# Ranking the last expert batch of an attention and mixture-of-experts kernel in two parts, with a new order of the head and of the tail

## What was changed

The last batch (20 token tiles) is ranked in two sets, of 12 and 8 token tiles, into one buffer. The second set's rows first fill what the first left free in each expert's last tile, and the rest goes into further tiles behind. The scatters go set by set; TensorE computes the second set's sums in the expert stage, at tile 4. The order of operations on VectorE and TensorE in the head is new. In the tail the pairs are loaded ahead of the three early stores, the last part of four tiles is two parts of two, and the weighted sum becomes y1 + e * y2 with one diagonal a token tile, where e is the ratio of the weights; the common factor is left to the normalisation, whose epsilon is scaled for it in a step of VectorE between the squares and the root.

```diff
@@ -55,11 +55,14 @@
 NB = len(BATCHES)
 BT = [end - first for first, end in BATCHES]
 RANKED = (NG - 1) * TG
-COUNTED = 1, 2, NG + 1
+SETS = BATCHES[:NB - 1] + ((TG + TS, NT - TG), (NT - TG, NT))
+NS = len(SETS)
+ST = [end - first for first, end in SETS]
+COUNTED = 1, 2, 4, 5
 BTURNS = [-(-(2 * n + E - 1) // STEP) for n in BT]
 FIRST = [sum(BTURNS[:r]) for r in range(NB)]
 TURNS = sum(BTURNS)
-MOST = max(BT)
+MOST = max(ST)
 ET = max(BTURNS) * STEP
 RING = 2 * TG
...
 ROWS_OUT = 2 * LAST_TOKENS + LT * P + P
 
-PARTS = tuple((k, k + ZT) for k in range(EARLY_TILES, NT, ZT))
+PARTS = tuple((k, k + ZT) for k in range(EARLY_TILES, NT - ZT, ZT)) + ((NT - ZT, NT - 2), (NT - 2, NT))
...
-        DT = E * F // P
-
-        def diag_of(at):
-            return diags[0][:, at] if at < DT else diags[1][:, at - DT + EARLY_TILES]
-
+        diag = w2[:].rearrange("p (t n) -> p t n", n=P)
         za = w13[:, 0:EARLY_TILES * D].rearrange("p (t d) -> p t d", d=D)
         stz = sb("stz", [P, NT, 6])
...
@@ -532,14 +554,11 @@
                     load(turn + 1, 1)
                 if turn < LAST:
                     store(turn, 0)
-            early_outs = EARLY_TILES // ZT
-            for k in range(early_outs):
-                store_out(k)
             sp.wait_ge(s_yo, 16 * USED)
             sp.wait_ge(s_z, EARLY_TILES)
             for n in range(len(PARTS)):
                 load_pairs(n)
-            for k in range(early_outs, len(OUTS)):
+            for k in range(len(OUTS)):
                 store_out(k)
...
+            for n in range(NS):
+                r = min(n, NB - 1)
                 pool.wait_ge(s_xgz[r], 16 * (1 if r == NB - 1 else BTURNS[r]))
-                pool.wait_ge(s_slots, 2 * r + 1)
+                pool.wait_ge(s_slots, 2 * n + 1)
                 if r == NB - 1:
-                    pool.wait_ge(s_mark1, 1)
-                for t in range(BT[r]):
-                    k = BATCHES[r][0] + t
+                    pool.wait_ge(s_mark1, n - NB + 2)
+                for k in range(*SETS[n]):
                     if k in ACT_ROWS:
                         pool.wait_ge(s_xn2, ACT_ROWS.index(k) + 1)
                     else:
                         pool.wait_ge(s_xn2v, VECTOR_ROWS.index(k) + 1)
-                    scatter(r, t, 0)
-                pool.wait_ge(s_slots, 2 * r + 2)
-                for t in range(BT[r]):
-                    scatter(r, t, 1)
+                    scatter(r, k, 0)
+                pool.wait_ge(s_slots, 2 * n + 2)
+                for k in range(*SETS[n]):
+                    scatter(r, k, 1)
 
...
@@ -905,8 +923,8 @@
 
             def late_deviations(n):
                 part = slice(*PARTS[n])
-                act.wait_ge(s_sqlate, PARTS[n][1] - EARLY_TILES)
-                nc.scalar.activation(sdz[:, part], varz[:, part], ACT.Sqrt, bias=eps[:], scale=1.0 / D).then_inc(s_sdlate, 1)
+                act.wait_ge(s_vlate, n + 1)
+                nc.scalar.activation(sdz[:, part], vz[:, part], ACT.Sqrt).then_inc(s_sdlate, 1)
 
...
 
             def slot_of(r):
-                rt_wait(r, 7)
-                V.scalar_tensor_tensor(by_expert(slot, r), wide(base[:], BT[r]), float(P), by_expert(pos2, r),
-                                       ALU.mult, ALU.add).then_inc(s_rt, 1)
+                if r == 3:
+                    dve.wait_ge(s_part, 9)
+                    V.tensor_tensor(by_expert(slot, r), placed[:].rearrange("p (e t) -> p e t", t=TG),
+                                    wide(row_first[:], TG), ALU.add).then_inc(s_rt, 1)
+                else:
+                    rt_wait(r, 7)
+                    V.scalar_tensor_tensor(by_expert(slot, r), wide(base[:], ST[r]), float(P), by_expert(pos2, r),
+                                           ALU.mult, ALU.add).then_inc(s_rt, 1)
+
+            def rows_free():
+
+                rt_wait(2, 4)
+                V.scalar_tensor_tensor(free[:], tiles[:], float(P), by_expert(inc, 2)[:, :, ST[2] - 1], ALU.mult,
+                                       ALU.subtract).then_inc(s_part, 1)
+
+            def rows_taken():
+
+                rt_wait(2, 7)
+                V.scalar_tensor_tensor(row_first[:], base[:], float(P), by_expert(inc, 2)[:, :, ST[2] - 1], ALU.mult,
+                                       ALU.add).then_inc(s_part, 1)
+
+            def more_tiles():
+
+                dve.wait_ge(s_part, 2)
+                rt_wait(3, 4)
+                V.tensor_tensor(tiles_more[:], tiles_all[:], tiles[:], ALU.subtract).then_inc(s_part, 1)
...
@@ -1339,6 +1430,33 @@
                 dve.wait_ge(s_ends, r + 1)
                 V.tensor_reduce(expert[:, 0:n], before[:, 0:n * 7].rearrange("p (j e) -> p j e", e=7), AX.X,
                                 ALU.add).then_inc(s_cols, 1)
+
+            def first_experts():
+
+                dve.wait_ge(s_ends, 3)
...
+                                cum[:, E - 1:E], float(1 - E), ALU.is_ge, ALU.mult).then_inc(s_exp, 1)
+
+            def experts_joined():
+
+                dve.wait_ge(s_exp, 3)
+                V.tensor_tensor(expert_rest[:], expert_late[:], past_first[:], ALU.add).then_inc(s_exp, 1)
+
+            def last_experts():
+
+                dve.wait_ge(s_exp, 4)
...
@@ -1415,27 +1533,29 @@
                     late_counts(slice(BT[1], TG))
                     expert_of(0)
                     columns_of(0)
-                q_filtered(f + 1)
                 running(g)
-                qk_product(f + 1)
                 rounded(g)
                 earlier_tiles(g)
                 expert_tiles(g)
-                qk_summed(f + 1)
                 earlier_rows(g)
                 tile_ends(g)
-                v_filtered(f + 1)
+                q_filtered(f + 1)
                 tile_starts(g)
                 slot_of(g)
+                qk_product(f + 1)
                 picked(g, 0)
                 inverted3(g)
                 slots_of(g, 0)
+                qk_summed(f + 1)
+                shifts3(g)
                 picked(g, 1)
-                shifts3(g)
+                if g == 0:
+                    norm3(0, 0, 1)
                 slots_of(g, 1)
+                v_filtered(f + 1)
                 largest(f + 1)
                 if g == 0:
-                    norm3(0, 0, 2)
+                    norm3(0, 1, 2)
...
@@ -1471,85 +1591,117 @@
             second_index(2)
             x1_of(2, 7)
             second_hot(2)
+            counts(2)
             first_output_weights(0)
-            counts(2)
             lead_of(2)
+            first_marks(2)
+            running(2)
+            norm3(1, 2, 3)
+            rounded(2)
+            earlier_tiles(2)
+            norm3(1, 3, 4)
+            expert_tiles(2)
+            earlier_rows(2)
             first_output_weights(1)
-            norm3(1, 2, TG)
+            tile_ends(2)
+            norm3(1, 4, 5)
+            tile_starts(2)
+            norm3(1, 5, 6)
+            slot_of(2)
+            norm3(1, 6, 7)
             inverted3(2)
+            picked(2, 0)
+            norm3(1, 7, TG)
             shifts3(2)
-            norm3(2, 0, TG)
+            slots_of(2, 0)
+            picked(2, 1)
+            norm3(2, 0, 1)
+            slots_of(2, 1)
+            norm3(2, 1, 2)
 
             scales2(3)
             y_part(3)
             x_part(3)
             highest(3)
+            x1_of(3, 0)
             is_highest(3)
+            x1_of(3, 1)
             first_places(3)
+            x1_of(3, 2)
             first_index(3)
+            x1_of(3, 3)
             first_hot(3)
-            first_marks()
+            x1_of(3, 4)
             without_first(3)
+            x1_of(3, 5)
+            hidden(0, 0)
             second_highest(3)
-            x1_of(3, 0)
+            x1_of(3, 6)
             is_second(3)
-            x1_of(3, 1)
+            x1_of(3, 7)
             second_places(3)
-            x1_of(3, 2)
+            hidden(1, 1)
             second_index(3)
-            x1_of(3, 3)
+            norm3(2, 2, 3)
             second_hot(3)
+            norm3(2, 3, 4)
             counts(3)
             lead_of(3)
-            hidden(0, 0)
-            dve.wait_ge(s_pfx, NB)
-            V.tensor_copy(last_sums[:], route_[:, 0:2 * E * BT[NB - 1]].rearrange("p (a n) -> p a n", a=2)).then_inc(s_last, 1)
-            x1_of(3, 4)
-            running(2)
-            x1_of(3, 5)
-            rounded(2)
-            earlier_tiles(2)
-            expert_tiles(2)
-            hidden(1, 1)
-            earlier_rows(2)
-            tile_ends(2)
-            x1_of(3, 7)
-            tile_starts(2)
-            slot_of(2)
-            x1_of(3, 6)
-            picked(2, 0)
             hidden(2, 2)
-            picked(2, 1)
-            slots_of(2, 0)
-            slots_of(2, 1)
+            norm3(2, 4, 6)
+            first_marks(3)
+            rows_free()
+            rows_taken()
             hidden(3, 3)
+            norm3(2, 6, TG)
             gaps(2)
+            last_variance()
+            hidden(4, 4)
```

(171 more changed lines are left out.)

106 lines of the change are left out of this document (72 added, 34 removed).

## What the kernel has to compute

```python
x = x + layernorm(attention(layernorm(x)))        # 16 heads, 64 frequencies kept, output projection
t = layernorm(x).reshape(4096, 128)
vals, idx = top_k(t @ router_w, 2)                # 8 experts
w = softmax(vals)
h = silu(t @ w1[e]) * (t @ w3[e])                 # F = 256
y = sum over the two picks of w * (h @ w2[e])
x = x + layernorm(y)
```

## The kernel as it stood

| | us |
|---|---|
| median of 3 runs | 245.35 |
| lowest, highest | 243.16, 247.01 |
| profiled execution | 243.18 |
| its span | 241.2 |
| PE busy | 224.0 (93%) |
| ACT busy | 167.7 (70%) |
| DVE busy | 153.3 (64%) |
| POOL busy | 150.6 (62%) |

### Profiler output for the unedited kernel

One profiled execution on the slowest core, in us unless ns is written; L12 is line 12 of the kernel. 1 busy time (PEld: TensorE's weight loads), 2 busy tenths in 40 slices (PEclk: granted clock), 3 DMA queues, 4 the chain that ended last, 5 costly groups with the idle time before them and its releaser, 6 DMA issues.

```text
span 241.2 us, 6022 instructions
## 1 busy us (share of the span) xinstructions
PE 224.0 (93%) x1731; PEld 188.7 (78%) x1732; DVE 153.3 (64%) x598; ACT 167.7 (70%) x617; POOL 150.6 (62%) x172
## 2 busy tenths in 40 slices
PE   8799999999959999999999399999999999999791
PEld 8677888788926776776888298988898888989691
DVE  3987477987999585555444137767675444418964
ACT  5474659997978767766677167777777777776083
POOL 8750920777772777777777777777777777771000
PEclk9999999997999999999999889999999999999998
DMA  5999998111142444434344935333333332114974
GB/s 149 334 290 423 410 442 379 63 49 56 55 142 58 142 142 137 129 117 128 107 135 49 224 76 134 104 82 107 97 87 89 104 94 90 56 50 134 301 226 146
DMA packets 41227, 37.01 MB, mean 153 GB/s; under 512 B 9347, under 2 KB 37507, under 8 KB 40822
## 3 DMA queue, kind: packets, MB, share of 16 engines
q1 hardware_dynamic: 36880, 27.84, 37.4%
q0 software_dynamic: 4320, 8.90, 11.8%
q10 hardware_dynamic: 6, 0.01, 0.0%
HBM read 18.88 MB, written 17.85 MB: 152 GB/s over the span
## 4 chain that ended last, share of the span: by engine, by line
PE 72%; DMA 9%; DVE 7%; ACT 4%; POOL 4%; issue 2%; SPq 0%; DVEq 0%; POOLq 0%
PE pair L1933 15%; PE pair L1847 9%; PE pair L1927 7%; PE pair L1840 5%; PE pair L1842 5%; PE pair L1841 5%; PE pair L1820 3%; PE pair L1685 3%; POOL xg L596 3%; PE pair L1749 3%; DMA zero<-xg 3%; PE pair L1736 3%; PE pair L1704 2%; PE pair L1792 2%; DMA yab<-yo 2%; ACT xn L896 2%
## 5 line engine op out<-in xcount | busy, mean ns | idle before, releaser
L596 POOL DMA_INDIRECT xg<-xn,slots x64 | 62.6, 978 | 34.1 <-issue 20.8
L1933 PEld LDWEIGHTS pair<-w,hidt 128*128 128x128 f32 x348 | 51.5, 192 | 20.2 <-issue 15.8
L1933 PE MATMUL pair<-w,hidt 128*128 x348 | 54.6, 280 | 0.1
L1178 DVE TENSOR_TENSOR hid<-pair,gate 128x256 f32<-128x256 f32 x87 | 36.8, 423 | 27.6 <-ACT gate L753 27.6
L639 POOL DMA_INDIRECT yo<-fill,out_rows x47 | 45.3, 963 | 14.3 <-issue 11.0
L753 ACT ACTIVATE gate<-pair 128x256 f32<-128x256 f32 x87 | 33.4, 384 | 24.5 <-PE pair L1842 14.3
L1685 PE MATMUL pair<-ones 128*128 128x128 bf16 x468 | 35.5, 225 | 1.5 <-DVE ones L927 1.1
L1173 DVE TENSOR_TENSOR xl<-pair,xh 128x128 fp32r<-128x128 f32 x60 | 17.5, 292 | 28.6 <-ACT xh L749 28.5
L1927 PE MATMUL pair<-front,hid 128*128 128x128 f32 x174 | 33.7, 276 | 0.0
L1685 PEld LDWEIGHTS pair<-ones 128*128 128x128 bf16 x468 | 32.1, 107 | 2.0 <-DVE ones L927 0.7
L844 ACT ACTIVATE hidt<-pair 128x256 f32<-128x256 f32 x87 | 33.2, 382 | 0.5
(11 more groups left out here) (205 smaller groups left out, 411.4 us busy)
## 6 DMA issues: line engine op xcount, KB each, us to landing
zero<-xg SPq DMA_DIRECT2D x22, 256.0 KB
xg<-fill SPq DMA_DIRECT2D x1, 3120.0 KB, 20.8
xg<-zero SPq DMA_DIRECT2D x5, 512.0 KB, 11.0
yg<-ye SPq DMA_DIRECT2D x10, 256.0 KB, 2.8
yab<-yo SPq DMA_DIRECT2D x5, 512.0 KB, 6.6
w<-in_w SPq DMA_DIRECT2D x1, 2048.0 KB, 13.9
out_x<-x SPq DMA_DIRECT2D x7, 256.0 KB, 2.8
x<-in_query SPq DMA_DIRECT2D x3, 512.0 KB, 8.0
```

Source lines behind the costliest of these rows:

```text
L596: pool.indirect_dma_start(out=xg[r], out_offset=bass.IndirectOffsetOnAxis(ap=slots[:, i, k:k + 1], axis=0), in_=xn2[:, k, 0:W if r == NB - ...
L1178: V.tensor_tensor(hid[:, k % 2, :], pb[2 + k % 2][:, F:2 * F], gate[:, k % 2, :], ALU.mult).then_inc(s_h, 1)
L1933: ins = T.matmul(pb[6 + k % 2][:, 0:D], hidt[:, k % 2, c * P:(c + 1) * P], w2[:, bass.ds(col + c * D, D)], start=(c == 0), stop=(c == FC - 1))
```

## A guess before measuring

The prediction took TensorE to carry the expert stage, except at tile 40, where it waits for a load behind the last batch's scatters. Its terms, -5.5 + 0.7 - 0.2 = -5.0 us, gave 240.4 us, range 237.0 to 243.8.

## Timing with the edit

Change in run time: -3.0%.

| | before | after |
|---|---|---|
| median, us | 245.12 | 237.22 |
| lowest, highest, us | 243.16, 247.01 | 236.97, 242.2 |
| profiled execution, its span, us | 243.18, 241.2 | 236.99, 234.5 |
| mean granted clock of the profiled execution | 0.983 | 0.997 |

The ratio is 0.970, 95% interval 0.9624 to 0.9776: faster. Measured once more, the changed kernel and the one before gave 238.17 and 244.58 us, ratio 0.9749, interval 0.9687 to 0.9812, whose upper end is less than 2% faster. The ratios leave out disturbed runs; the medians hold all.

The account below looks back on a forecast made before the run.

Parts of the forecast that it names:

- The stop at tile 40: Expert stage, first row block of the last batch: TensorE loses 6.0 us behind its late load; some 5.5 come back.
- GpSimd's 4.01 us: GpSimd's idling ahead of the last batch's first scatter: the split removes it, so the last scatter ends about 4 us earlier.
- The load would start near 125.8: Tile 40's load: starts near 125.8, or near 126 when its buffer is free, and lands at 132.5 to 133.
- The price at the start of the experts: VectorE ranks twelve tiles ahead of the last group's scales; first hidden tiles 1 to 1.5 us later, charged 0.7 us.
- The tail: After the experts: diagonals, early rows' inverse, loads ahead of stores and shorter last part together give net -0.2 us.
- some 0.8 us delays the loads: Tail: ten diagonals ahead of the early rows' inverse, 2.0 us, of which some 0.8 us delays the loads.
- the last part: Tail's end: two tiles, half of 1.13 us and of its squares, 1.0 us saved, less a variance step per part.
- Diagonals off the chain: Tail: 40 diagonals become 20, 7.92 us to 4, but they were off the chain.
- Sum: Whole kernel: -5.5 at the stop, +0.7 at the experts' start, -0.2 in the tail, -5.0 us in all.

## Looking back

### Why the prediction was right in its sign and main mechanism, and where it missed

The prediction was 240.4 us in a range of 237.0 to 243.8; measured were 237.2 and, in a second measurement, 238.2 us, against 245.1 and 244.6 us before. The first lies only 0.2 us inside the range, at its fast end. The main cause of the outcome is GpSimd's chain of scatters: the last batch's rows are on their way without a stop, so the load that TensorE waits for at tile 40 of 87 starts at 125.90 in place of 129.80 us, and TensorE's idle time there falls from 3.80 to 0.87 us. Together with an earlier start of that chain and the loads of the pairs ahead of the stores, it is all of the gain within about 1 us: with a stop of GpSimd, the old order in the head's loop and the stores ahead of the loads put back, and all else left new, the kernel took as long as before (ratio 1.0002, 0.9957 to 1.0047).

- *The stop at tile 40 costs 6.0 us and some 5.5 come back.* The size before was right, 5.9 us when both ends are read from one view. After, 1.6 us remain, so 4.2 come back. What failed is the time at which TensorE would want the load: its landing was put at 132.5 to 133 us against a want at 132.7. It landed at 132.4, just ahead of that, but TensorE, 1.2 us ahead of before by then, wanted it at 131.5. With GpSimd's stop put back alone (4.42 us of idle time in its profile) TensorE idled 3.07 us there and the kernel took 0.9872 of the time before, 3.0 us more than the changed kernel's 0.9749.
- *GpSimd's 4.01 us.* The prediction took all of them as the price of the late slots. They may be larger in this profile than in others: the same added wait on GpSimd made a stop of 4.42 us in a profile with two falls of the clock in the head and of 1.52 us in one with none, and the profile of before has one such fall. How much of the 4.01 us that is, no run shows.
- *The load would start near 125.8.* It did (125.90), in part by luck, as two errors cancelled: the chain of scatters began 1.26 us earlier than before (41.30 against 42.56), which the prediction did not have, and that was given back by slower scatters (0.3 us), by 3.02 in place of 2.28 us from the last scatter to its landing, and by the 0.3 us that GpSimd idles between any two scatters. With the old order in the head's loop alone the first scatter was at 42.84, while the time, 239.2 us, could not be told from the changed kernel's by the ratios.
- *The price at the start of the experts, +0.7 us.* The first hidden tiles were to come 1 to 1.5 us later; tile 0 was 2.42 us earlier. About 1.4 us of that are no part of the change: the profile of before has an episode of the lower clock at 55 to 60 us (0.66), and one such episode moved tile 0 by that much in the changed kernel too. Of the rest, 1.0 us, 0.81 is TensorE's wait for the counts, which is gone. The price was paid later: the first twelve tiles took 19.3 in place of 17.7 us, in every kernel that ranks the last batch in two sets with the start unchanged, 0.77 of it as one idle stretch of TensorE at 89.4 us, released by VectorE. Without the episode that would leave tile 11 some 0.6 us late, near the 0.7, but made up of other parts: luck. Nor does this term add to the one at the stop: TensorE waits for the load in both kernels, so its lead ahead of tile 40 only sets the length of the wait. With TensorE started 1.36 us later on purpose, and an episode of 1.4 us, tile 40 was 1.94 us later: TensorE no longer waited, and the load itself was held by the buffer that TensorE had yet to free.
- *The tail, -0.2 us.* The step that failed: "some 0.8 us delays the loads". It took the early rows' additions for what releases the loads. Their wait is for the landed scatters and for sums that were long ready; the additions release only the stores, which stood ahead of the loads in SyncE's queue. With the order of before put back alone the loads went out 2.7 us later, counted from the last tile on, and the kernel took 0.9839 of the time before (241.4 us), 2.2 us more than the changed kernel by the ratios, which a wide interval leaves open; from the last tile to the end it took 3.7 us more, a fall of the clock behind TensorE's wait included, and 1.9 us more in the kernel with all three put back, which had no such fall. The second step that failed here is the last part: two parts of two tiles were to save 1.0 us less the variance steps. They cost 0.5: the variance step of a part waits behind the additions of the part before it on VectorE, so two short parts take 2.3 us where one of four takes 1.79. The tail gained 1.2 us net, 1.9 at the first squares less 0.7 on the way to the last additions.
- *Diagonals off the chain:* halving them, 7.92 to 4.08 us, was forecast to move nothing. No run takes it alone; with all that stays new together the time is that of before within about 1 us. The new variance step did not lengthen the parts of four: their additions begin every 1.79 us (223.48, 225.26, 227.05, 228.84), as before, when TensorE set that pace and not VectorE.
- *Sum:* -5.0 forecast, -7.9 and -6.4 us by the medians, -6.7 between the two profiles. Up to tile 40 the profiles give -5.4 (the load 4.1 earlier, 1.3 from faster products behind it) where the start and the stop together were put at -4.8. So the term that was mis-sized most is the tail, -0.2 where it gave -1.2. The rest of the 7.9 us is no term of the sum: the profiled execution of before took 243.18 us, as little as the fastest of its four runs, against their median of 245.12.

A stop also costs clock: around and behind 3.80 us of idling the granted clock was 0.80 of full speed in the mean of 133 to 140 us, a part of it at the lower level, and behind 0.87 us of idling it stayed at 1.00. The Trainium skill, "TensorE: Matmul & The Clock Gate", Part 1, describes a gate with two levels, 1.2 and 2.4 GHz, that follows how busy the engine has been. These two windows agree with it. Not all falls here stand behind idle time, as the last section shows.

All 64 scatters stand on GpSimd's queue, at 1.26 us from one to the next, so their number, the time of the first and the stops between them set the time of the last. The Trainium skill, "DMA: Bandwidth & Descriptors", Issuing engine by pattern, gives indirect transfers to GpSimd, and the trace agrees.

### What to carry to other kernels

Where one engine issues a long row of transfers and another waits for the last, look for the idle time inside the row: here closing 3.7 us of it moved the load 3.9 us (with the earlier start and the later landing), and in the profile after only 1.4 us were left before the consumer's own buffer would have held the load. In a queue that runs in order, ask for each entry what it waits for and what stands behind it: three stores that nothing waited for held the loads that TensorE waited for by 2.7 us. Count a later price too, 1.6 us here: work taken from before a critical start and put into the stage behind it is paid there when its engine's order puts it ahead of what the critical engine needs. And read a stop's size in a profile together with the clock ahead of it: the same wait was 1.52 us long in one profile and 4.42 in another.

### What the runs showed of the hardware that was not expected

TensorE's granted clock falls to the lower level in the head of this kernel, in some runs and not in others. The mean clock over six runs of the changed kernel went from 0.972 to 0.997 and the time from 240.78 to 237.35 us; over 17 runs of the kernel before it was 0.950 to 0.983. The windows of the profiles show where (window, then busy us and instructions of PE, PEld, DVE, ACT and POOL, granted clock, DMA share, GB/s); first the kernel before:

```profile
50.00:55.00 5.00, 5.00 (x59) 4.87 (x58) 4.66 (x29) 4.92 (x25) 3.78 (x5) 1.00 0.18 56
55.00:60.00 5.00, 5.00 (x27) 4.37 (x26) 3.27 (x18) 3.39 (x18) 3.78 (x5) 0.66 0.17 54
133.00:140.00 7.00, 3.50 (x13) 2.77 (x14) 0.72 (x2) 1.61 (x6) 5.17 (x7) 0.80 0.92 208
```

and the kernel with GpSimd's stop put back alone:

```profile
36.00:42.00 6.00, 6.00 (x40) 4.88 (x38) 3.88 (x22) 4.62 (x24) 0.00 (x0) 0.72 0.84 358
50.00:55.00 5.00, 5.00 (x29) 3.93 (x28) 3.32 (x19) 4.21 (x20) 3.78 (x5) 0.66 0.17 54
```

The clock fell at 55 us in the kernel before though the page counts TensorE busy in the whole of the 5 us ahead. What it did there from 51.4 us on were, but for two products of 64 columns, products of 16 and then of 8 columns in turn with 128-column dummies. Two of the rows (timeline, before):

```profile
51.45 0.35 PE L1784 MATMUL pair<-zs,back 128*128 128x16 f32 x2
...
52.83 0.34 PE L1704 MATMUL pair<-rwc,yab 128*128 128x8 f32 x2
```

In the changed kernel one episode costs about 1.5 us: tile 0 is copied at 70.55 us without one and at 73.49 and 73.51 us in two kernels that have the same head and two episodes each. Whether the new order of the head has fewer such episodes is open: the changed kernel has none in its two profiles, but three experiments with the same head have one or two.
